# A four-model graph network on one core: a packed table of its own for the attribute pass

## The chip, the cores and the metric

The kernel runs on one core of a Trainium2 chip, as one program. Its engines are TensorE (PE, with its weight loads listed apart as PEld), VectorE (DVE), ScalarE (ACT), GpSimd (POOL) and SyncE (SP), which here only issues DMAs; 16 DMA engines serve all queues. The metric is the device time of one execution in microseconds, median over the runs. DRAM means the chip's off-core memory; everything else named lives in the core's on-chip memory.

## The reference

Four graph networks run one after the other over the same graph of N = 6250 nodes and E = 106250 edges, with 128 features per node; after each the input is added and a layer norm taken.

```python
# L0, 4 layers: agg = segment_sum(x[src], dst);  h = (1+eps) x + agg; two linears with batch norms; x = h + x
# L1:
    neighbor_features = x[col] @ W_T_w.T + W_T_b                 # row, col = src, dst
    temporal_encodings = temporal_features @ T_w.T + T_b         # edge_attr_64: 106250 x 64
    aggregated = jax.ops.segment_sum(messages, row, num_segments=num_nodes)
    return jax.nn.relu(self_features + aggregated)
# L2: ea = silu(edge_attr_16 @ We + be); 4 layers: agg = segment_sum(relu(x[src] + ea), dst); h = x + agg; two linears, norm
# L3: attention over the edges, with Eh = edge_attr_128 @ WE
```

L0 and L2 read the source node and sum at the destination. L1 goes the other way: it reads x at the destination and sums at the source. Since its linears come after the sum, the kernel sums the raw x rows and, beside them, the 64 edge attributes (with two columns of ones for the biases: 66 columns, `AX`).

## The kernel before

**The edge tables.** Edges are sorted into slots by (destination tile, source tile), a tile being 125 nodes. Four slots make a unit; 128 units make a group; there are 272 groups (`GROUPS`), 34816 units, 139264 slots. The stage `scatter` writes one record of `REC` = 328 floats (1312 bytes) per slot into the DRAM table `rec`: Eh (128 floats, `AT_EH`), ea (128, `AT_EA`), the 64 attributes and two ones (66, `AT_A64`), and a few words of node numbers. Units are stored in source order of one kind and read back in another through the index `unit_at`; reading units (not single edges) is what makes one indirect DMA of 128 rows fetch 512 edges.

**An edge pass** (`edges`) has two phases over the 272 groups, and there are nine passes: four "sum" (L0), one "attr" (L1), four "msg" (L2).

- In the *expand phase* DVE builds one-hot matrices (line 1425), PE multiplies them with the node rows (line 803, 8 recorded matmuls a group), ACT copies the result from PSUM to a ring of Q = 8 slots (line 1049), and SP stores each slot to DRAM (line 590). ACT may refill slot q when the store out of it has landed (`stored[q]`). For "sum" and "msg" the store goes to the table `msg_units`, one row of 512 floats per unit. For "attr" it goes into `rec` itself, over the ea column of every record.
- In the *reduce phase* GpSimd, once all stores have landed, gathers one group of units per indirect DMA into a ring of 8 slots (line 706), waiting for `seg_done` before it reuses a slot. DVE builds one-hots (line 1443), PE sums the group (line 820; 8 recorded matmuls), and DVE adds the result (line 1457). For "attr" the gather takes whole records of a unit (4 x 328 floats) and PE makes 8 more recorded matmuls, over the 66 attribute columns (line 823). Those wide slots didn't fit one place, so `att_slot` spreads them: four in the buffer `big`, three in `gath`, one over the tensor `rows`.

Between the passes lie dense stages (linears and norms) that use few DMAs.

**The ea table.** L2 needs ea contiguous. So after the expand phase of the last "sum" pass SP issues 16 DRAM-to-DRAM copies (`COPIES`, line 602) of ea from `rec` into `ea_units`. The "attr" expand phase, which overwrites that column, waits for them (`ea_kept`). In the "msg" reduce phases SP loads ea back, 256 KB a group.

**Order.** Each engine walks the same list of stages (`network`) and waits on `stage_done` between them. SP's DMAs go out in program order on one queue; ACT's and GpSimd's go on two others. In the stage `setup` SP writes a blank record into the tail of `rec` (line 509), and small blanks into `pair_s` and `msg_units`.

Of the kernel before, what the change touches and what calls it, by code (L numbers as in the profile page):

```python
# [71 lines left out]
REC = 328  # L72
AT_EH, AT_EA, AT_A64, AT_META = 0, D, 2 * D, 2 * D + AX
MSG_W = UNIT * D
XT, HT, AC, NA, RE = range(5)


# [130 lines left out]
def program(nc, A):  # L208
    ctx = ExitStack()
    with ctx:  # L210
# [14 lines left out]
        node_row = {w: nc.dram_tensor(f"node_row_{w}", [UNITS], I32) for w in "ds"}  # L225
        msg_units = nc.dram_tensor("msg_units", [UNITS + P, MSG_W], F32).ap()

        tile_row = nc.dram_tensor("tile_row", [4, GCOLS, P], I32).ap()
        key_row = nc.dram_tensor("key_row", [E_PAD], U16).ap()
        dst_tile_row = nc.dram_tensor("dst_tile_row", [E_PAD], U8).ap()  # L230
# [109 lines left out]
        def of_small(shape):  # L340
# [30 lines left out]
            .rearrange("p (g w) -> p g w", w=2)  # L371


        att_re = part_of_big([P, Q // 2, UNIT * REC], RE * NODES_PAD)
        att_gath = gath[:, :, :].rearrange("p r f -> p (r f)")[:, 0:(Q // 2 - 1) * UNIT * REC]\
            .rearrange("p (r w) -> p r w", w=UNIT * REC)
        assert UNIT * REC <= R_AT["v_b2"]


        def att_slot(q):  # L380
            if q < Q // 2:
                return att_re[:, q, :]
            return att_gath[:, q - Q // 2, :] if q < Q - 1 else rows[:, 0:UNIT * REC]
# [27 lines left out]
        pair_made, pair_out, rows_out, src_in = sem("pair_made"), sem("pair_out"), sem("rows_out"), sem("src_in")  # L411
        pair_in, words_made = sem("pair_in"), sem("words_made")
        stored, gathered, ea_in = (sems(k, Q) for k in ("stored", "gathered", "ea_in"))
        row_in = sems("row_in", 2 * Q // RING)
        row_hot, rows_mm, evicted = sem("row_hot"), sem("rows_mm"), sem("evicted")
        onehot_ready, seg_done, seg_added = sem("onehot_ready"), sem("seg_done"), sem("seg_added")
# [70 lines left out]
        unit_ring = gath[:, :, :].rearrange("p r (k f) -> p r k f", f=D)  # L487


        def units_of(way, g):  # L490
            if way == "attr":
                return rec[ds(g * GSLOTS, GSLOTS), AT_EA:AT_EA + D].rearrange("(p j) w -> p j w", j=UNIT)
            return msg_units[ds(g * P, P), :].rearrange("p (j w) -> p j w", j=UNIT)


        @block.sync
        def _(sp):
            def setup(n):

                for w, name in (("d", "dst"), ("s", "src")):  # L500
                    sp.dma_start(key_i[w], A[f"{name}_key"]).then_inc(keys_in, 16)
                sp.dma_start(src_v, A["src_val"]).then_inc(vals_in, 16)
                for dst, src in ((weights[:, :], A["weights"]), (feats[:, :], A["feats"]),
                                 (rows[:, :], A["rows"].partition_broadcast(P)),
                                 (attr_w[:, :], A["attr_w"]),
                                 (nat(NA), A["x"].rearrange("(t p) w -> p t w", p=NT))):
                    sp.dma_start(dst, src).then_inc(loaded, 16)
                sp.wait_ge(blank_made, 1)
                sp.dma_start(rec_units[SURE * P:UNITS + P, :].rearrange("(g p) w -> p g w", p=P),
                             blank.rearrange("p j w -> p (j w)").unsqueeze(1)  # L510
                             .to_broadcast([P, GROUPS + 1 - SURE, UNIT * REC])).then_inc(tail_blank, 16)
                sp.dma_start(pair_s[0:UNITS, :].rearrange("(p g) w -> p (g w)", p=P), pair_blank.rearrange("p g w -> p (g w)"))\
                  .then_inc(zeroed, 16)
                sp.dma_start(msg_units[UNITS:UNITS + P, :].rearrange("p (j w) -> p j w", j=UNIT), blank[:, :, 0:D])\
                  .then_inc(zeroed, 16)

            def prepare():

# [11 lines left out]
            def scatter(n):  # L530
# [21 lines left out]
                sp.wait_ge(zeroed, 16 * 2)  # L552
# [25 lines left out]
            def edges(n, way, l):  # L578
                w = own[way][0]
                base, laps_before = n["edges"] * GROUPS, n["edges"] * TRIPS  # L580
                if way == "attr":
                    sp.wait_ge(ea_kept, 16 * COPIES)

                def lap(i, first, last):
                    for h in range(2):

                        for q in range(Q):
                            g = i * (2 * Q) + h * Q + q
                            sp.wait_ge(evicted, base + g + 1)
                            sp.dma_start(units_of(way, g), unit_ring[:, q, :, :]).then_inc(stored[q], 16)  # L590
                laps(sp, TRIPS // 2, lap)
                if n["edges"] == 0:

                    units_by = pair_s[0:UNITS, :].rearrange("(g p) w -> p g w", p=P)
                    with nc.allow_non_contiguous_dma(reason="one word of each unit"):
                        sp.dma_start(node["s"][:, :].bitcast(I32), units_by[:, :, 0]).then_inc(src_in, 16)
                        sp.dma_start(unit_at["s"][:, :], units_by[:, :, 1]).then_inc(src_in, 16)
                if way == "sum" and l == LAYERS - 1:

                    for k in range(COPIES):  # L600
                        u = slice(k * UNITS // COPIES, (k + 1) * UNITS // COPIES)
                        sp.dma_start(ea_units[u, :].rearrange("u (j w) -> u j w", j=UNIT),
                                     rec[u.start * UNIT:u.stop * UNIT, AT_EA:AT_EA + D]
                                     .rearrange("(u j) w -> u j w", j=UNIT)).then_inc(ea_kept, 16)
                if way == "msg":
                    before_it = n["edges", way]

                    def load_ea(i, first):
                        for q in range(Q):
                            if not first:  # L610
                                sp.wait_ge(msg_sum, before_it * GROUPS + i * Q + q - Q + 1)
                            sp.dma_start(ea_r[:, q, :], ea_units[ds((i * Q + q) * P, P), :]).then_inc(ea_in[q], 16)
                    rolled(sp, TRIPS, load_ea)
# [28 lines left out]
        def _(pool):  # L642
# [51 lines left out]
            def edges(n, way, l):  # L694
                w = own[way][2]
                base, laps_before = n["edges"] * GROUPS, n["edges"] * TRIPS
                units = rec_units if way == "attr" else msg_units
# [12 lines left out]
            def attn(n):  # L710
# [14 lines left out]
        def _(pe):  # L725
# [64 lines left out]
            def edges(n, way, l):  # L790
                _, nat_row, _, _ = own[way]
                base, laps_before = n["edges"] * GROUPS, n["edges"] * TRIPS

                def rows_of(i, first, last):
                    at_ = tiles_of(PE_E, nat_row, i * Q, Q)
# [12 lines left out]
                def sums(i, first, last):  # L808
                    for q in range(Q):
# [6 lines left out]
                        if not (first and q < RING):  # L816
                            pe.wait_ge(seg_added, base + g - RING + 1)
                        for j in range(UNIT):
                            x = att_slot(q)[:, j * REC + AT_EA:j * REC + AT_EA + D] if way == "attr" else unit_ring[:, q, j, :]
                            ins = pe.matmul(ps[:, RING + r, 0:NT], x, hots[:, r, j, :], start=j == 0, stop=j == UNIT - 1)  # L820
                        if way == "attr":
                            for j in range(UNIT):
                                ins = pe.matmul(ps[0:AX, RING + r, P:P + NT],  # L823
                                                att_slot(q)[:, j * REC + AT_A64:j * REC + AT_A64 + AX], hots[:, r, j, :],
                                                start=j == 0, stop=j == UNIT - 1)
                        ins.then_inc(seg_done, 1)
                laps(pe, TRIPS, sums)
# [145 lines left out]
        def _(act):  # L973
# [59 lines left out]
            def edges(n, way, l):  # L1033
                w = own[way][0]
                base, laps_before = n["edges"] * GROUPS, n["edges"] * TRIPS


                def load_rows(i, k, w=w):
# [4 lines left out]
                def keep_rows(i, first, last):  # L1043
                    for h in range(2):
                        for q in range(Q):
                            act.wait_ge(rows_mm, base + i * (2 * Q) + h * Q + q + 1)
                            if not (first and h == 0):
                                act.wait_ge(stored[q], 16 * (laps_before + i * 2 + h))
                            act.activation(unit_ring[:, q, :, :], ps[:, q % RING, :].rearrange("p (k f) -> p k f", f=D),  # L1049
                                           ACT.Copy).then_inc(evicted, 1)  # L1050

                            if q % RING == 0 and not last:
# [194 lines left out]
        def _(dve):  # L1247
# [165 lines left out]
            def edges(n, way, l):  # L1413
                _, _, w, sum_row = own[way]
                base, laps_before = n["edges"] * GROUPS, n["edges"] * TRIPS

                def row_hots(i, first, last):
                    for h in range(2):
# [365 lines left out]
```

## Times and profile before

| | us |
|---|---|
| median of 3 runs | 10575.96 |
| range of the runs | 10571.47 to 10580.74 |
| profiled execution, its time | 10580.74 |
| profiled execution, its span | 10579.0 |

Over the span PE is busy 76%, PEld 67%, DVE 64%, ACT 35%, POOL 47%; the DMAs move 2527.05 MB. These shares are means over stages with different limits, so the phases are read one by one. Phases of the edge passes, from the first to the last start of their matmuls (us from the span's start):

| pass | expand | length | reduce | length |
|---|---|---|---|---|
| sum 0 | 1977.4 to 2232.4 | 255.0 | 2246.0 to 2603.7 | 357.7 |
| sum 1 | 2690.2 to 2949.0 | 258.8 | 2959.0 to 3319.1 | 360.1 |
| sum 2 | 3405.4 to 3656.9 | 251.5 | 3667.0 to 4028.5 | 361.5 |
| sum 3 | 4114.9 to 4367.2 | 252.3 | 4380.6 to 4735.6 | 355.0 |
| attr | 5074.5 to 5380.7 | 306.2 | 5398.4 to 5877.4 | 479.0 |
| msg 0 | 5969.3 to 6220.1 | 250.8 | 6235.5 to 6627.4 | 391.9 |
| msg 1 | 6694.6 to 6947.5 | 252.9 | 6962.8 to 7351.1 | 388.3 |
| msg 2 | 7417.1 to 7672.4 | 255.3 | 7687.8 to 8080.6 | 392.8 |
| msg 3 | 8145.2 to 8398.6 | 253.4 | 8412.1 to 8802.9 | 390.8 |

### The profile page before, as it was taken

To read this page: it belongs to the slowest core of one execution; us is meant where nothing else is said; L and a number is where in the kernel's file an instruction comes from. 1 tells how busy PE (TensorE), PEld (TensorE's weight loads), DVE (VectorE), ACT (ScalarE), POOL (GpSimd) and SP (SyncE) were. 2 spreads that over 40 slices of the span, in tenths; PEclk is the share of its full clock that TensorE was granted. 3 is DMA by queue.
4 is the path that set the end of the run, shared out by engine and by line. 5 is a ranking of instruction groups with operands and counts; after the bars stand their busy time and mean duration, and the time that the engine had idled before them with its cause. 6 is when DMAs were issued, how large, how long until landed. Compare 5 with 4: busy or idle time off the path is not lost.

```text
span 10579.0 us, 217788 instructions
## 1 busy us (share of the span) xinstructions
PE 8067.3 (76%) x56538; PEld 7130.7 (67%) x56539; DVE 6752.5 (64%) x15646; ACT 3739.3 (35%) x7526; POOL 4968.9 (47%) x4705
## 2 busy tenths in 40 slices
PE   4799980588887987883789887887977885677663
PEld 3566760586876977873789886876966865666663
DVE  5577760256566565566456479588597697666665
ACT  0122220320612504304510454644645544444443
POOL 0777777246064171360035037056073173777772
PEclk7555555799998998996899999999999997888885
DMA  8766667895774965990899599697997994666665
GB/s 339 197 211 213 212 197 21 182 266 166 277 224 142 329 197 192 365 364 12 229 342 384 219 357 364 248 358 283 327 358 255 348 366 146 160 162 161 162 153 64
DMA packets 1830029, 2527.05 MB, mean 239 GB/s; under 512 B 523347, under 2 KB 1053109, under 8 KB 1829497
## 3 DMA queue, kind: packets, MB, share of 16 engines
q1 hardware_dynamic: 1292060, 1275.33, 38.7%
q0 software_dynamic: 318912, 1049.17, 30.7%
q10 hardware_dynamic: 218909, 200.87, 6.9%
q8 instruction: 57, 0.93, 0.0%
q14 instruction: 91, 0.75, 0.0%
HBM read 1640.52 MB, written 955.49 MB: 245 GB/s over the span
## 4 chain that ended last, share of the span: by engine, by line
PE 22%; POOL 7%; DVE 7%; issue 6%; ACT 4%; DMA 3%; SPq 2%; DVEq 2%; ACTq 0%; POOLq 0%
PE ps L803 10%; PE ps L820 8%; POOL big L716 7%; DVE gath L1450 3%; ACT gath L1068 3%; PE ps L823 2%; DMA big<-kv_table,src_at 2%; SPq L590 2%; ACT big L1204 1%; DVE heads L1526 0%; DVE gath L1522 0%; PE ps L945 0%; DVEq L478 0%; DMA gath<-msg_units,unit_at_d 0%; DMA big<-rec 0%
## 5 line engine op out<-in xcount | busy, mean ns | idle before, releaser
L706 POOL DMA_INDIRECT gath<-msg_units,unit_at_d x2176 | 2321.4, 1067 | 3373.8 <-DMA msg_units<-gath 2693.0
L820 PE MATMUL ps<-onehot,gath 128*128 128x125 f32 x18224 | 2588.8, 286 | 623.9 <-ACT gath L1068 351.3
L820 PEld LDWEIGHTS ps<-onehot,gath 128*128 128x128 f32 x18224 | 2216.3, 192 | 987.9 <-issue 554.4
L803 PE MATMUL ps<-big,onehot 125*128 x19584 | 2273.3, 278 | 497.2 <-DVE onehot L1425 455.8
L803 PEld LDWEIGHTS ps<-big,onehot 125*128 125x128 f32 x19584 | 2230.7, 193 | 542.5 <-issue 535.3
L1425 DVE TENSOR_SCALAR onehot<-row_b,part 125x512 f32<-125x512 uint8 x2448 | 1188.3, 486 | 1178.0 <-PE ps L803 1129.5
L1049 ACT ACTIVATE gath<-ps 128x512 f32<-128x512 f32 x2448 | 1462.8, 598 | 1310.8 <-PE ps L803 1193.5
L1443 DVE TENSOR_TENSOR onehot<-iota,node_d 128x500 f32<-128x500 f32 x2176 | 1466.3, 674 | 173.8 <-PE ps L820 115.2
L716 POOL DMA_INDIRECT big<-kv_table,src_at x1088 | 1099.0, 1010 | 534.2 <-issue 300.9
L678 POOL DMA_INDIRECT rec<-big,idx_ring x832 | 972.5, 1169 | 281.1 <-issue 244.8
L1457 DVE TENSOR_TENSOR big<-big,ps 128x125 f32 x2448 | 688.9, 281 | 573.4 <-PE ps L820 404.0
L1068 ACT ACTIVATE gath<-gath 128x512 f32<-128x512 f32 x1088 | 685.7, 630 | 930.3 <-DVE gath L1450 930.2
L1120 ACT ACTIVATE big<-ps,feats 128x250 f32 x125 | 53.9, 470 | 2000.3 <-PE ps L885 2000.1
L1450 DVE TENSOR_TENSOR gath<-gath,big 128x512 f32<-128x512 f32 x1088 | 745.1, 685 | 21.4 <-DMA gath<-msg_units,unit_at_d 20.9
L834 PE MATMUL ps<-big,weights 125*128 x2176 | 356.7, 315 | 291.6 <-DVE weights L1499 290.8
L1078 ACT ACTIVATE onehot<-iota,weights 128x125 f32<-128x125 f32 x1088 | 344.7, 388 | 645.6 <-PE ps L845 599.7
L834 PEld LDWEIGHTS ps<-big,weights 125*128 125x128 f32 x2176 | 312.3, 221 | 328.1 <-issue 327.9
L843 PE MATMUL ps<-onehot,gath 128*128 128x125 f32 x2176 | 385.7, 332 | 190.7 <-DVE gath L1538 183.9
L1516 DVE TENSOR_TENSOR gath<-big,ps 128x512 f32<-128x512 f32 x272 | 186.8, 687 | 507.0 <-DMA big<-kv_table,src_at 496.5
L843 PEld LDWEIGHTS ps<-onehot,gath 128*128 128x128 f32 x2176 | 338.2, 237 | 232.6 <-issue 141.3
L706 POOL DMA_INDIRECT big<-rec,unit_at_s x136 | 134.5, 989 | 763.3 <-DMA rec<-gath 664.3
L784 PE MATMUL ps<-weights,big 128*128 128x128 f32 x1664 | 421.0, 433 | 84.6 <-ACT big L1011 54.3
(216 smaller groups left out, 9254.7 us busy)
## 6 DMA issues: line engine op xcount, KB each, us to landing
msg_units<-gath SPq DMA_DIRECT2D x2176, 256.0 KB, 4.8
big<-ea_units SPq DMA_DIRECT2D x1088, 256.0 KB, 4.9
row_b<-node_row_s ACTq DMA_DIRECT2D x544, 256.0 KB, 5.2
ea_units<-rec SPq DMA_DIRECT2D x16, 4352.0 KB, 55.0
rec<-gath SPq DMA_DIRECT2D x272, 256.0 KB, 6.7
big<-rec SPq DMA_DIRECT2D x272, 256.0 KB
big<-in_attr_t SPq DMA_DIRECT2D x208, 256.0 KB
rec<-big SPq DMA_DIRECT2D x1, 43296.0 KB, 154.2
```

The source lines that it names most:

```text
L678: pool.indirect_dma_start(rec, bass.IndirectOffsetOnAxis(ap=idx_ring[:, q, k:k + 1], axis=0), rec_r[:, q, k, :], None).then_inc(rec_out[q] ...
L706: pool.indirect_dma_start(att_slot(q) if way == "attr" else gath[:, q, :], None, units, bass.IndirectOffsetOnAxis(ap=unit_at[w][:, g:g + 1 ...
L716: pool.indirect_dma_start(kv_r[:, q, k, :], None, table["kv"], bass.IndirectOffsetOnAxis(ap=src_at[:, g * PER + k:g * PER + k + 1], axis=0))\
L803: ins = pe.matmul(ps[:, r, c], onehot[0:NT, r, c], big[0:NT, ds(at_[q] + NA * NODES_PAD, D)], start=True, stop=True)
L820: ins = pe.matmul(ps[:, RING + r, 0:NT], x, hots[:, r, j, :], start=j == 0, stop=j == UNIT - 1)
L843: pe.matmul(ps[:, q, 0:NT], sc, hots[:, q, k, :], start=k == 0, stop=k == PER - 1)
L1049: act.activation(unit_ring[:, q, :, :], ps[:, q % RING, :].rearrange("p (k f) -> p k f", f=D), ACT.Copy).then_inc(evicted, 1)
L1068: act.activation(gath[:, q, :], gath[:, q, :], ACT.Relu).then_inc(msg_ready, 1)
L1425: dve.tensor_scalar(onehot[0:NT, r, :].rearrange("p (j u) -> p j u", u=P), row_b[0:NT, (h * Q + q) // RING, q % RING * GSLOTS:(q % RING + ...
L1443: dve.tensor_tensor(hots[:, r, :, :], iota[:, 0:NT].unsqueeze(1).to_broadcast([P, UNIT, NT]), node[w][:, ds(g * UNIT, UNIT)].unsqueeze(2). ...
L1450: dve.tensor_tensor(gath[:, q, :], gath[:, q, :], ea_r[:, q, :], ALU.add).then_inc(msg_sum, 1)
L1457: ins = dve.tensor_tensor(a, a, ps[:, RING + r, 0:NT], ALU.add)
```

## The change

A new DRAM table `att_units` holds, per unit, 512 floats of x and behind them 4 x 66 floats of attributes: `ATT_W` = 776 floats, 3104 bytes a unit. `rec` is no longer written by the "attr" pass and no longer gathered by it.

```diff
+ATT_W = UNIT * (D + AX)
...
+        att_units = nc.dram_tensor("att_units", [UNITS + P, ATT_W], F32).ap()
...
-        att_re = part_of_big([P, Q // 2, UNIT * REC], RE * NODES_PAD)
-        att_gath = gath[:, :, :].rearrange("p r f -> p (r f)")[:, 0:(Q // 2 - 1) * UNIT * REC]\
-            .rearrange("p (r w) -> p r w", w=UNIT * REC)
...
+        att_r = part_of_big([P, Q, ATT_W], RE * NODES_PAD)
+        a64_r = att_r[:, :, MSG_W:].rearrange("p r (k f) -> p r k f", f=AX)
...
-        def units_of(way, g):
-            if way == "attr":
-                return rec[ds(g * GSLOTS, GSLOTS), AT_EA:AT_EA + D].rearrange("(p j) w -> p j w", j=UNIT)
-            return msg_units[ds(g * P, P), :].rearrange("p (j w) -> p j w", j=UNIT)
+        def unit_ring(way):
+            return (att_r[:, :, 0:MSG_W] if way == "attr" else gath[:, :, :]).rearrange("p r (k f) -> p r k f", f=D)
+
+        def unit_table(way):
+            return att_units if way == "attr" else msg_units
...
-                sp.dma_start(rec_units[SURE * P:UNITS + P, :].rearrange("(g p) w -> p g w", p=P),
+                sp.dma_start(rec_units[SURE * P:UNITS, :].rearrange("(g p) w -> p g w", p=P),
                              blank.rearrange("p j w -> p (j w)").unsqueeze(1)
-                             .to_broadcast([P, GROUPS + 1 - SURE, UNIT * REC])).then_inc(tail_blank, 16)
+                             .to_broadcast([P, GROUPS - SURE, UNIT * REC])).then_inc(tail_blank, 16)
...
-                sp.dma_start(msg_units[UNITS:UNITS + P, :].rearrange("p (j w) -> p j w", j=UNIT), blank[:, :, 0:D])\
-                  .then_inc(zeroed, 16)
+                for units, w in ((msg_units, D), (att_units, D + AX)):
+                    sp.dma_start(units[UNITS:UNITS + P, :].rearrange("p (j w) -> p j w", j=UNIT), blank[:, :, 0:w])\
+                      .then_inc(zeroed, 16)
...
-                if way == "attr":
-                    sp.wait_ge(ea_kept, 16 * COPIES)
...
-                            sp.dma_start(units_of(way, g), unit_ring[:, q, :, :]).then_inc(stored[q], 16)
+                            sp.dma_start(units[ds(g * P, P), 0:MSG_W].rearrange("p (j w) -> p j w", j=UNIT),
+                                         ring[:, q, :, :]).then_inc(stored[q], 16)
...
+                if way == "sum":
+
+                    for k in range(l * COPIES // LAYERS, (l + 1) * COPIES // LAYERS):
+                        u = slice(k * UNITS // COPIES, (k + 1) * UNITS // COPIES)
+                        sp.dma_start(att_units[u, MSG_W:].rearrange("u (j w) -> u j w", j=UNIT),
+                                     rec[u.start * UNIT:u.stop * UNIT, AT_A64:AT_A64 + AX]
+                                     .rearrange("(u j) w -> u j w", j=UNIT)).then_inc(a64_kept, 16)
...
                 if way == "msg":
                     before_it = n["edges", way]
+                    sp.wait_ge(ea_kept, 16 * COPIES)
...
+                if way == "attr":
+                    pool.wait_ge(a64_kept, 16 * COPIES)
...
-                        att_slot(q) if way == "attr" else gath[:, q, :], None, units,
+                        ring[:, q, :], None, units,
```

So the attributes reach `att_units` by 16 new DRAM-to-DRAM copies, four after the expand phase of each "sum" pass. The blanks of `setup` change a little: one group less in `rec`, one small table more. PE, ACT and DVE run the same instructions in the same order, with other buffers as operands.

SP's program at the end of the expand phase of the second "sum" pass. Names are destination <- source; the last figures are the shape of the copy, whose last dimension is one contiguous run. Before:

```order
L590 ISA
L590 DMA msg_units<-gath 128x512
L170 REGISTER_ALU
L170 COMPARE_AND_BRANCH
L590 DMA msg_units<-gath 128x512 x32
L170 UNCONDITIONAL_BRANCH
```

and in the changed kernel:

```order
L586 ISA
L586 DMA msg_units<-gath 128x512
L171 REGISTER_ALU
L171 COMPARE_AND_BRANCH
L586 DMA msg_units<-gath 128x512 x16
L599 DMA att_units<-rec 2176x4x66 x4
L586 DMA msg_units<-gath 128x512 x16
L171 UNCONDITIONAL_BRANCH
```

Four copies of 8704 runs of 66 floats now stand between the last stores of this pass and the first stores of the next (of the 32 stores, 16 are the tail of this pass and 16 the head of the next).

The same queue between the last "sum" pass and the "attr" pass, before:

```order
L590 DMA msg_units<-gath 128x512 x16
L602 DMA ea_units<-rec 8704x128 x16
L590 DMA rec<-gath 512x1x128 x16
L170 UNCONDITIONAL_BRANCH
L170 ISA
```

and in the changed kernel:

```order
L586 DMA msg_units<-gath 128x512 x16
L599 DMA att_units<-rec 2176x4x66 x4
L606 DMA ea_units<-rec 8704x128 x16
L586 DMA att_units<-big 128x512 x16
L171 UNCONDITIONAL_BRANCH
```

The "attr" stores were 512 runs of 128 floats each and are 128 runs of 512 floats; the four attribute copies stand ahead of the 16 of ea.

## Rows read from the trace of the kernel before

**Rows 1.** stretch, length, busy PE, PEld, DVE, ACT, POOL; PE clock, DMA share, GB/s

```profile
2690.00:2949.00 259.00, 251.74 (x2176) 247.67 (x2176) 134.31 (x272) 161.92 (x271) 0.00 (x0) 0.99 0.95 337
5075.00:5381.00 306.00, 270.53 (x2176) 255.05 (x2175) 132.90 (x271) 160.79 (x270) 0.00 (x0) 0.99 1.10 282
5969.00:6220.00 251.00, 248.49 (x2174) 245.83 (x2175) 134.21 (x273) 161.82 (x271) 0.00 (x0) 0.99 0.97 348
2959.00:3319.00 360.00, 304.87 (x2175) 263.53 (x2176) 235.35 (x540) 0.00 (x0) 274.80 (x269) 1.00 0.69 197
4381.00:4736.00 355.00, 306.61 (x2176) 264.24 (x2175) 233.36 (x540) 0.00 (x0) 267.28 (x267) 0.99 1.09 381
5398.00:5877.00 479.00, 478.42 (x4348) 478.23 (x4349) 288.49 (x811) 0.00 (x0) 259.84 (x269) 1.00 0.98 380
1800.00:1900.00 100.00, 0.00 (x0) 0.00 (x0) 0.00 (x0) 0.00 (x0) 68.33 (x72) 0.50 2.03 14
```

**Rows 2.** line 803, four expand phases: ns min/median/max, first and last start

```profile
L803 PE MATMUL ps<-big,onehot x2176: 274/275/575, 2690.2 to 2949.0; 125*128 x198
...
L803 PE MATMUL ps<-big,onehot x2176: 275/275/574, 4114.9 to 4367.2; 125*128 x198
...
L803 PE MATMUL ps<-big,onehot x2176: 274/275/574, 5074.5 to 5380.7; 125*128 x198
...
L803 PE MATMUL ps<-big,onehot x2176: 274/275/574, 5969.3 to 6220.1; 125*128 x198
```

**Rows 3.** waits, 5060 to 5390 us: total us, times, longest us

```profile
ACT gath L1049 <- DMA rec<-gath: 79.6, 161, 1.2
...
ACT gath L1049 <- PE ps L803: 30.5, 68, 3.1
```

**Rows 4.** the chain that ended last, inside 5100 to 5370: start, us, what

```profile
5125.47 1.05 SPq L590
5127.82 1.21 SPq L590
```

**Rows 5.** DMA issues: tensors, queue, count, KB each, median us to landing

```profile
msg_units<-gath SPq DMA_DIRECT2D x2176, 256.0 KB, 4.8
...
ea_units<-rec SPq DMA_DIRECT2D x16, 4352.0 KB, 55.0
rec<-gath SPq DMA_DIRECT2D x272, 256.0 KB, 6.7
...
node_row_d<-node_d SPq DMA_DIRECT2D x1, 136.0 KB, 112.2
```

**Rows 6.** lines 820, 823, three reduce phases: ns min/median/max, first and last start

```profile
L820 PE MATMUL ps<-onehot,gath x2176: 274/275/547, 2959.0 to 3319.1; 128*128 128x125 f32 x198
...
L820 PE MATMUL ps<-onehot,gath x2176: 275/275/545, 4380.6 to 4735.6; 128*128 128x125 f32 x198
...
L820 PE MATMUL ps<-onehot,big x1088: 273/275/547, 5398.4 to 5869.5; 128*128 128x125 f32 x182
...
L823 PE MATMUL ps<-onehot,rows x272: 267/270/272, 5414.1 to 5877.4; 128*66 128x125 f32 x136
```

**Rows 7.** line 706, gathers of two reduce phases, and their time to landing

```profile
L706 POOL DMA_INDIRECT gath<-msg_units,unit_at_d x272: 942/946/1448, 2955.5 to 3314.5; - x136
...
DMA to landing us min/median/max: 3.5/3.7/3.9
...
L706 POOL DMA_INDIRECT gath<-msg_units,unit_at_d x272: 940/946/1452, 4374.2 to 4728.3; - x136
...
DMA to landing us min/median/max: 5.4/5.6/6.5
```

**Rows 8.** the SP queue in 4365 to 4740: start, us, what

```profile
4368.52 367.03 SPq L602 DMA_DIRECT2D ea_units<-rec  x16
```

**Rows 9.** the GpSimd queue in 5378 to 5410: start, us, what

```profile
5393.61 0.94 POOL L706 DMA_INDIRECT big<-rec,unit_at_s  x1 [664.32 <-DMA rec<-gath]
```

**Rows 10.** what the SP queue waited for in 0 to 350

```profile
SPq L523 <- DMA rec<-big: 1.3, 1, 1.3
```

More of the change, by code:

```diff
@@ L371, in program @@
             .rearrange("p (g w) -> p g w", w=2)
-        att_re = part_of_big([P, Q // 2, UNIT * REC], RE * NODES_PAD)
-        att_gath = gath[:, :, :].rearrange("p r f -> p (r f)")[:, 0:(Q // 2 - 1) * UNIT * REC]\
-            .rearrange("p (r w) -> p r w", w=UNIT * REC)
[L377 to L383, printed above, removed]
+        att_r = part_of_big([P, Q, ATT_W], RE * NODES_PAD)
+        a64_r = att_r[:, :, MSG_W:].rearrange("p r (k f) -> p r k f", f=AX)
         ea_r = part_of_big([P, Q, MSG_W], HT * NODES_PAD)
@@ L413, in program @@
         stored, gathered, ea_in = (sems(k, Q) for k in ("stored", "gathered", "ea_in"))
+        a64_kept = sem("a64_kept")
         row_in = sems("row_in", 2 * Q // RING)
@@ L485, in program @@
         PASSES = ("sum",) * LAYERS + ("attr",) + ("msg",) * LAYERS
-        unit_ring = gath[:, :, :].rearrange("p r (k f) -> p r k f", f=D)
-        def units_of(way, g):
-            if way == "attr":
-                return rec[ds(g * GSLOTS, GSLOTS), AT_EA:AT_EA + D].rearrange("(p j) w -> p j w", j=UNIT)
-            return msg_units[ds(g * P, P), :].rearrange("p (j w) -> p j w", j=UNIT)
+        def unit_ring(way):
+            return (att_r[:, :, 0:MSG_W] if way == "attr" else gath[:, :, :]).rearrange("p r (k f) -> p r k f", f=D)
+        def unit_table(way):
+            return att_units if way == "attr" else msg_units
         @block.sync
@@ L551, in scatter @@
                 sp.wait_ge(rows_moved, 32)
-                sp.wait_ge(zeroed, 16 * 2)
+                sp.wait_ge(zeroed, 16 * 3)
                 sp.wait_ge(loaded, 16 * (5 + PER))
@@ L580, in edges @@
                 base, laps_before = n["edges"] * GROUPS, n["edges"] * TRIPS
-                if way == "attr":
-                    sp.wait_ge(ea_kept, 16 * COPIES)
+                ring, units = unit_ring(way), unit_table(way)
                 def lap(i, first, last):
@@ L696, in edges @@
                 base, laps_before = n["edges"] * GROUPS, n["edges"] * TRIPS
-                units = rec_units if way == "attr" else msg_units
+                ring, units = att_r if way == "attr" else gath, unit_table(way)
                 if w == "s":
                     pool.wait_ge(src_in, 16 * 3)
+                if way == "attr":
+                    pool.wait_ge(a64_kept, 16 * COPIES)
                 for q in range(Q):
@@ L792, in edges @@
                 base, laps_before = n["edges"] * GROUPS, n["edges"] * TRIPS
+                ring = unit_ring(way)
                 def rows_of(i, first, last):
@@ L818, in sums @@
                         for j in range(UNIT):
-                            x = att_slot(q)[:, j * REC + AT_EA:j * REC + AT_EA + D] if way == "attr" else unit_ring[:, q, j, :]
-                            ins = pe.matmul(ps[:, RING + r, 0:NT], x, hots[:, r, j, :], start=j == 0, stop=j == UNIT - 1)
+                            ins = pe.matmul(ps[:, RING + r, 0:NT], ring[:, q, j, 0:D], hots[:, r, j, :],
+                                            start=j == 0, stop=j == UNIT - 1)
                         if way == "attr":
                             for j in range(UNIT):
-                                ins = pe.matmul(ps[0:AX, RING + r, P:P + NT],
-                                                att_slot(q)[:, j * REC + AT_A64:j * REC + AT_A64 + AX], hots[:, r, j, :],
+                                ins = pe.matmul(ps[0:AX, RING + r, P:P + NT], a64_r[:, q, j, :], hots[:, r, j, :],
                                                 start=j == 0, stop=j == UNIT - 1)
@@ L1035, in edges @@
                 base, laps_before = n["edges"] * GROUPS, n["edges"] * TRIPS
+                ring = unit_ring(way)
                 def load_rows(i, k, w=w):
@@ L1048, in keep_rows @@
                                 act.wait_ge(stored[q], 16 * (laps_before + i * 2 + h))
-                            act.activation(unit_ring[:, q, :, :], ps[:, q % RING, :].rearrange("p (k f) -> p k f", f=D),
+                            act.activation(ring[:, q, :, 0:D], ps[:, q % RING, :].rearrange("p (k f) -> p k f", f=D),
                                            ACT.Copy).then_inc(evicted, 1)
@@ L1415, in edges @@
                 base, laps_before = n["edges"] * GROUPS, n["edges"] * TRIPS
+                ring = unit_ring(way)
                 def row_hots(i, first, last):
```

## The prediction

> **What bounds the kernel now.** I first cut the nine edge passes into their phases by the first and last start of the matmuls of lines 803 and 820, then read busy time and DMA share of each phase, then its waits. Eight of the nine expand phases look alike: the quickest takes 250.8 us and the slowest 258.8 us [rows 2], the other six lie between (table in the profile section), mean 253.75 us. In them PE is busy 248.49 of 251 us [rows 1]: TensorE sets the pace. The attr expand phase, from 5074.5 to 5380.7 [rows 2], takes 306.2 us, though its matmuls have the same count and the same 275 ns. PE is busy only 270.53 of 306 us there, the DMA share is 1.10 and yet only 282 GB/s move, against 337 and 348 GB/s in the others [rows 1]. The waits say who is late: ScalarE waits 79.6 us in 161 places for the stores into `rec`, more than for PE (30.5 us) [rows 3], and the chain runs through SP's store line, piece after piece [rows 4]. These stores carry the same 256 KB as those to `msg_units`, but land after 6.7 instead of 4.8 us [rows 5]; they are cut into runs of 512 bytes, the others into runs of 2048.
>
> The sum reduce phases are paced otherwise: PE is busy 304.87 of 360 us, GpSimd 274.80 and the DMA share is 0.69 [rows 1]. GpSimd issues 272 gathers of 946 ns plus a gap between them [rows 7], about 1.3 us a group. The attr reduce phase is purely PE's: 478.42 of 479 us busy [rows 1], twice the matmuls, although its DMA share of 0.98 at 380 GB/s is close behind.
>
> **The change, part by part.** The sum is made against the profiled execution, 10580.7 us (span 10579.0 and 1.7 around it).
>
> *The attr stores.* 272 stores of 512 runs become 272 stores of 128 runs of 2048 bytes, the form of the other eight passes; their issue order is unchanged. What is late next is PE. I take the mean of the eight, 253.75 us: 306.2 - 253.75 = 52.5 us saved. The new rows lie 3104 bytes apart instead of back to back, which no row shows. Bounds: the quickest neighbour (-55), and, since the neighbours already have shares of 0.95 and 0.97 where 1.10 is the most an expand phase reaches [rows 1], some 5% stretch if the runs cost a little more each (266 us, -40).
> The Trainium skill (DMA: Bandwidth & Descriptors, section How a descriptor splits into AXI transactions) says that a run that doesn't start on a 256-byte boundary also pays for the bytes between that boundary and its start. By my estimate from that page rows at a 3104-byte step start 112 bytes past a boundary on average, 67.5 beats for 64. If the stores alone grew by that 5%, the phase would still be PE's; it moves no term.
>
> *The handover of attr.* From the last expand matmul (5380.7) to the first reduce matmul (5398.4) [rows 2, 6] are 17.7 us: the first gather is issued at 5393.6, when the last store has landed [rows 9]. With nothing behind the stores the handover takes 10.0 us (sum 1: 2949.0 to 2959.0), with the ea copies behind them 13.4 us (sum 3: 4367.2 to 4380.6) [rows 2, 6]. Nothing is queued behind the attr stores: about 10.7 us with the larger first gather, 7 us saved (3 to 8).
>
> *The attr reduce phase.* Gathers shrink from 5248 to 3104 bytes a unit and PE's work stays. PE idles less than 1 us in it, so I take 1 us saved (0 to 3). The DMA gain is worth nothing here.
>
> *The attribute copies.* Per sum pass four DRAM-to-DRAM copies of 8704 runs of 264 bytes, 34816 runs. The nearest row is the ea copy: 8704 runs of 512 bytes, 16 of them issued over 367.03 us [rows 8], 22.9 us each, beside the gathers. Four such are 92 us of a reduce phase of some 357 us; the other end is the 4-byte store of `node_row_d`, also 34816 runs, 112.2 us to landing [rows 5]. Either way they end inside the phase, and SP has nothing else to do until the next pass. What they cost is what they take from the gathers. In sum 3, ea copies lie beside the whole phase: DMA share 1.09 instead of 0.69 [rows 1], gathers land in 5.6 instead of 3.7 us [rows 7]. The phase is not longer for it: 355.0 us against 360.1 [rows 6]. The ring holds 8 gathers, some 10 us of work, so 2 us more latency hide. I take 0 for the steady part, in all four passes (-3 to +8 each). The handovers of sum 1 and sum 2, which now also have copies queued behind the last stores, should rise from 10.0 to 13.4 us: 7 us lost (0 to 10). Sum 0 has loads of `pair_s` there already (13.6 us by the table of phases), sum 3 the ea copies.
> In sum 3 the ea copies come about 92 us later. They end near 4830 to 4870, beside dense stages; their old waiter starts at 5074 and their new one, the ea load behind the first msg expand phase, at 6220. Hidden.
>
> *The removed wait on ea and the new one on the attributes.* SP's wait for ea ahead of the attr stores held nothing, since the last copy was issued by 4735.6. The new wait of GpSimd is met over 500 us early. Behind it stands the first attr gather, for which PE waits; without that cover it would cost microsecond for microsecond.
>
> *The blanks.* SP's chain in the setup ends in the blank of `rec`, for which it waits 1.3 us [rows 10]. That blank loses 656 KB of 43296, and one of 388 KB is added behind: between -1.3 and +2 us, I take 0.
>
> Sum: -52.5 - 7 - 1 + 7 = -53.5, hence 10527.2 for an execution like the profiled one. That one is the slowest of the three shown; the median lies 4.8 us below, so the forecast for the median is 10522 us, 0.5% faster. A change within 0.2% (21 us, 10555 to 10597) is what this measurement can't tell from none.
>
> **The rivals.**
> 1. *The small writes stall the gathers; slower.* The attribute copies write 264-byte runs to DRAM, and the only small DRAM writes in the trace are dear: while the 4-byte ones run, the DMA share is 2.03 at 14 GB/s [rows 1]. If they fill the engines so for 112 us of each sum reduce phase, GpSimd's gathers run at half pace there, and since GpSimd's own issue leaves no room to catch up, 56 us are lost a pass: 4 x 56 = 224, and 10576 + 224 - 53.5 = 10746 us. It decides from 53.5 / 4 = 13.4 us a pass. Against it: the ea copies, and the 512-byte stores into `rec`, move 282 GB/s or more with starts just as odd.
> The Trainium skill's DMA: Bandwidth & Descriptors (section Specifications) asks for at least 512 bytes a run and says that below this the engine reads, modifies and writes. By that rule these copies behave like the 4-byte ones, and this rival's time follows; this case's trace has no 264-byte DRAM write, so it neither agrees nor disagrees.
> 2. *The attr stores stay late.* Rows 3104 bytes apart are no better than the strided ones. The waits would stay with the stores and only the smaller run count help: the phase at 280 to 306 us, 10548 to 10576. For it: the neighbours' DMA share is already 0.97. Against: what set attr apart from its neighbours was the number of runs, at equal bytes, and that falls to theirs.
> 3. *The copies help, as in sum 3.* That phase is 5 us shorter than that of sum 1 with DMAs beside it, which may be chance. If it is the copies that do it, sum 0 to 2 gain up to 5 us each for the part they cover, and the handovers lose nothing: 10522 - 7 - 10 = 10505.
>
> **How the numbers follow.** Forecast with its own spread (10508 to 10545): 0.77. Rival 3: 0.08. Rival 2: 0.07, half of it still over 0.2% faster. Rival 1: 0.08, of which 0.065 slower, 0.01 within 0.2% and 0.005 still faster, by how much of it comes. Faster: 0.77 + 0.08 + 0.035 + 0.005 = 0.89; same 0.035 + 0.01 = 0.045; slower 0.065. The range runs from rival 3 to the edge of rival 2 with 5 us a pass lost to the copies: 10500 to 10550.
>
> **What would show it.** Right: the attr expand phase at 251 to 262 us with ScalarE's waits on stores near nothing and PE busy as in the neighbours; attr handover near 11 us; attr reduce phase still 476 to 479 us with its DMA share well below 0.98; sum reduce phases at 353 to 363 us with the attribute copies landed within some 120 us of their start. Wrong: gathers in sum 0 to 2 that land after 8 us or more and a PE that waits on them, sum reduce phases over 370 us, or an attr expand phase in which ScalarE still waits for stores.

## The result: 2.3% slower, where 0.5% faster was forecast

| | before | changed |
|---|---|---|
| median, us | 10577.5 (4 runs) | 10818.19 (4 runs, 10807.36 to 10831.54) |
| ratio to before, 95% interval | 1 | 1.0229 (1.0217 to 1.0242) |

The time lies outside the range of 10500 to 10550, and near the first rival's 10746 us. The profiled execution of the changed kernel is a quick one (span 10774.1 us, 195.1 more than before), so the phases below add up to less than the medians differ. Phases as in the table of before:

| pass | expand | handover | reduce | before: expand, handover, reduce |
|---|---|---|---|---|
| sum 0 | 256.2 | 14.1 | 422.6 | 255.0, 13.6, 357.7 |
| sum 1 | 255.2 | 23.3 | 415.5 | 258.8, 10.0, 360.1 |
| sum 2 | 255.1 | 22.9 | 420.2 | 251.5, 10.1, 361.5 |
| sum 3 | 255.1 | 24.8 | 411.9 | 252.3, 13.4, 355.0 |
| attr | 247.7 | 11.6 | 478.4 | 306.2, 17.7, 479.0 |

The attr pass gains 65.2 us (58.5 in the expand phase, 6.1 in the handover, 0.6 in the reduce phase), more than the forecast's 60.5. The four sum reduce phases lose 235.9 us and their handovers 38.0. The sum expand phases are 4.0 us longer together, and the rest of the program is 17.6 us shorter in this execution (235.9 + 38.0 + 4.0 - 65.2 - 17.6 = 195.1).

First the changed kernel's stretches, with the columns of [rows 1]: sum 1's reduce phase up to 3180 and from there on, then the attr expand and reduce phases.

```profile
3029.00:3180.00 151.00, 82.47 (x544) 80.28 (x545) 58.48 (x134) 0.00 (x0) 67.16 (x67) 0.75 1.19 175
3180.00:3445.00 265.00, 227.46 (x1634) 197.33 (x1633) 176.24 (x406) 0.00 (x0) 200.48 (x197) 1.00 0.70 198
...
5346.00:5594.00 248.00, 246.82 (x2176) 245.47 (x2176) 133.23 (x272) 161.90 (x271) 0.00 (x0) 0.99 1.00 352
5605.00:6084.00 479.00, 478.61 (x4352) 478.48 (x4352) 290.10 (x814) 0.00 (x0) 267.79 (x269) 1.00 0.75 225
```

The attr phases are as forecast: PE busy 246.82 of 248 us where [rows 1] had 270.53 of 306, and in the reduce phase the DMA share falls from 0.98 to 0.75 with nothing to gain from it. The loss is in the first row: in 151 us only 67 gathers are issued, 2.25 us each, against 197 in the 265 us after it, 1.35 us each. The kernel before, in the first 151 us of the same phase:

```profile
2959.00:3110.00 151.00, 128.01 (x913) 111.29 (x914) 98.85 (x228) 0.00 (x0) 116.06 (x115) 0.99 0.70 199
```

There 115 gathers are issued and PE is busy 128.01 us, against 82.47 in the changed kernel. The granted clock is 0.99 before and 0.75 in the changed kernel.

Then the SP queue in 3004 to 3450, and the gathers' time to landing in 3029 to 3180, and in 3200 to 3440:

```profile
3007.19 127.31 SPq L599 DMA_DIRECT2D att_units<-rec  x4
...
DMA to landing us min/median/max: 11.3/12.4/13.2
...
DMA to landing us min/median/max: 3.5/3.7/3.9
```

The four attribute copies occupy the queue for 127 us, and each lands only 94.1 us (median) after its issue, so they last until about 3180; for as long as they run, a gather lands after 12.4 us instead of 3.7. The ring of 8 slots covers some 10 us. Beside the ea copies it was 5.6 us [rows 7]. Who waits, in 3029 to 3180:

```profile
PE ps L827 <- DMA gath<-msg_units,unit_at_d: 91.4, 12, 23.1
POOL gath L713 <- PE ps L827: 80.2, 35, 8.8
```

and in 2959 to 3110 of the kernel before:

```profile
PE ps L820 <- DMA gath<-msg_units,unit_at_d: 19.4, 31, 9.7
```

(The longest wait of each, 23.1 and 9.7 us, is the handover and ends where the stretch begins.) The waits form a circle: PE waits for gathers, GpSimd for the slots that PE frees, and the slow link is the time that a gather takes to land. PE's waits for gathers fill all of its idle time in the stretch (91.4 - 23.1 is 68.3, and 68.3 + 82.47 is 150.8 of 151). The lower clock has a small part at most: the 8 matmuls of a group take 1.21 us there and 1.11 after it (82.47 us for 544 matmuls, 227.46 for 1634), while the step from gather to gather grows by 0.90 us.

### The profile page after: what moved, and what is told of

Read it like the earlier page. It is cut to its first block, busy times and chain, and to the rows that moved or that the text cites. A ratio compares the mean times of both kernels' runs of the same rounds, so it can differ in the third digit from the quotient of the medians.

```text
span 10774.1 us, 217805 instructions
## 1 busy us (share of the span) xinstructions
PE 8040.4 (75%) x56538; PEld 7164.2 (66%) x56539; DVE 6746.2 (63%) x15646; ACT 3738.2 (35%) x7526; POOL 4968.2 (46%) x4705
## 4 chain that ended last, share of the span: by engine, by line
PE 23%; DVE 7%; POOL 7%; issue 6%; ACT 4%; DMA 3%; DVEq 1%; ACTq 0%; POOLq 0%; SPq 0%
PE ps L811 12%; PE ps L827 8%; POOL big L723 6%; DVE gath L1459 3%; ACT gath L1076 3%; PE ps L831 2%; DMA big<-kv_table,src_at 2%; ACT big L1212 1%; DMA big<-rec 1%; DVE heads L1535 0%; DVE gath L1531 0%; DVE gath L1547 0%; PE ps L952 0%; DVE big L1720 0%; DVE stats L1675 0%
## 5 line engine op out<-in xcount | busy, mean ns | idle before, releaser
L827 PE MATMUL ps<-onehot,gath 128*128 128x125 f32 x17408 | 2509.4, 293 | 869.4 <-ACT gath L1076 350.9
L827 PEld LDWEIGHTS ps<-onehot,gath 128*128 128x128 f32 x17408 | 2183.2, 199 | 1195.6 <-issue 788.2
L1057 ACT ACTIVATE gath<-ps 128x512 f32<-128x512 f32 x2176 | 1299.3, 597 | 1167.3 <-PE ps L811 1165.6
L713 POOL DMA_INDIRECT big<-att_units,unit_at_s x272 | 271.3, 998 | 799.6 <-DMA att_units<-big 600.1
L850 PE MATMUL ps<-onehot,gath 128*128 128x125 f32 x2176 | 387.2, 333 | 188.2 <-DVE gath L1547 182.0
L850 PEld LDWEIGHTS ps<-onehot,gath 128*128 128x128 f32 x2176 | 339.8, 238 | 228.2 <-issue 130.4
```

The source lines that it names most:

```text
L713: pool.indirect_dma_start(ring[:, q, :], None, units, bass.IndirectOffsetOnAxis(ap=unit_at[w][:, g:g + 1], axis=0)).then_inc(gathered[q], 16)
L827: ins = pe.matmul(ps[:, RING + r, 0:NT], ring[:, q, j, 0:D], hots[:, r, j, :], start=j == 0, stop=j == UNIT - 1)
L850: pe.matmul(ps[:, q, 0:NT], sc, hots[:, q, k, :], start=k == 0, stop=k == PER - 1)
L1057: act.activation(ring[:, q, :, 0:D], ps[:, q % RING, :].rearrange("p (k f) -> p k f", f=D), ACT.Copy).then_inc(evicted, 1)
```

## The experiments

The place of the loss was plain; open was what makes these copies dear when the ea copies, with the same number of runs a copy and twice the bytes, cost nothing. Three theories: A, runs under 512 bytes are slow; B, DRAM writes that begin or end inside a line (an aligned block of memory, of a size to be found) are slow; C, any copy beside the gathers is. All variants keep the new attr pass and alter the copies or the row layout of `att_units`. In the kind that starts with 512-byte pieces two slots of the gather ring lie in `gath` again. Boundaries are counted from the start of the DRAM table (where the tables themselves begin isn't on record). Diffs show the lines that matter; "..." marks what is left out.

### Same bytes, longer runs

```diff
-                        sp.dma_start(att_units[u, MSG_W:].rearrange("u (j w) -> u j w", j=UNIT),
-                                     rec[u.start * UNIT:u.stop * UNIT, AT_A64:AT_A64 + AX]
-                                     .rearrange("(u j) w -> u j w", j=UNIT)).then_inc(a64_kept, 16)
+                        sp.dma_start(att_units[u, MSG_W:], rec_units[u, 0:UNIT * AX]).then_inc(a64_kept, 16)
```

> The changed kernel, with each attribute copy moving the first 264 floats of every unit's record block (one run of 1056 bytes a unit) in place of its four 66-float attribute pieces: same bytes, same place, a quarter of the runs; the attribute sums are then of other columns. Theory A (the small runs are what costs, each a fixed time at the DMA engines): the sum reduce phases come back from 412-423 us to 355-362 us, the handovers to 10-14 us, total 10577 - 60 = about 10515 us. Theory B (DRAM writes that begin or end inside a line cost, whatever the size): a quarter of the runs has a quarter of the ends, so 14 us a phase stay, about 10580 us. Theory C (any DRAM-to-DRAM copy beside the gathers costs): unchanged, about 10815 us.

Measured: 10512.99 us, ratio 0.9953 (0.9936 to 0.997); reduce phases 357.7, 354.6, 372.5 and 358.1 us. Theory C falls: copies of these bytes in this place don't cost what the small runs cost (only sum 2's phase is longer than before, 372.5 against 361.5 us, and why stays open). The run doesn't part A from B: B's 10580 us counted the ends of these runs as bad, but runs of 1056 bytes at a 3104-byte step have them on 32-byte boundaries.

### Run length against boundaries

```diff
-ATT_W = UNIT * (D + AX)
+ATT_W = 1024
+MO, PITCH, SO, CW, CO = 512, 128, 200, 128, 56
...
-                        sp.dma_start(att_units[u, MSG_W:].rearrange("u (j w) -> u j w", j=UNIT),
-                                     rec[u.start * UNIT:u.stop * UNIT, AT_A64:AT_A64 + AX]
+                        sp.dma_start(att_units[u, MO:MO + UNIT * PITCH].rearrange("u (j w) -> u j w", j=UNIT)[:, :, 0:CW],
+                                     rec[u.start * UNIT:u.stop * UNIT, SO:SO + CW]
                                      .rearrange("(u j) w -> u j w", j=UNIT)).then_inc(a64_kept, 16)
...
```

`CW` is the piece in floats, `SO` where it starts in the record, `ATT_W` the row; the other variants of this kind alter these numbers alone.

> The changed kernel with 1024 floats a unit in att_units: behind the 512 of x lie four pieces of 128 floats, each holding the last 56 floats of ea, the 66 attributes and 6 words behind them, copied in runs of 512 bytes that start on 512-byte boundaries in att_units. The attr expand phase uses the old ring; six gather slots lie in big, two in gath. Same number of runs as the changed kernel, twice the bytes. Theory A (a threshold in run length lies between 264 and 512 bytes): sum reduce phases 353-362 us as beside the ea copies, attr expand 250-256, attr reduce 477-480, total about 10520 us, faster than both kernels. Theory B (partial lines): the same, since no write ends inside a line. Theory C (any copy, or the number of runs at any length): no better than the changed kernel, 10800 us or more.

> As the variant with 512-byte pieces, but pieces of 80 floats: runs of 320 bytes, 832 floats a unit, so that each write starts on a 64-byte boundary and covers whole 64-byte lines. Theory A (what is under 512 bytes is slow): sum reduce phases stay at 410-420 us, total about 10810 us. Theory B (only writes that begin or end inside a line are slow): 355-362 us, total about 10520 us.

> As the variant with 512-byte pieces, but pieces of 130 floats: runs of 520 bytes, 1032 floats a unit, so that writes are over 512 bytes but begin and end at odd multiples of 8 bytes. Theory A (size alone): sum reduce phases 355-362 us, total about 10520 us. Theory B (partial lines at both ends): sum reduce phases stay at 410-420 us, total about 10810 us.

Measured: 512 bytes 10486.71 us, ratio 0.9934 (0.9917 to 0.995); 320 bytes 10513.68 us, 0.9958 (0.9942 to 0.9975); 520 bytes 10797.07 us, 1.0226 (1.0209 to 1.0243). Runs of 320 bytes are fast and runs of 520 slow: with 520 the reduce phases take 419.3 to 436.5 us, somewhat more than B's 410 to 420. Theory A falls both ways, and B stands. Sum 1's reduce matmuls and its four copies on the SP queue, for 512 bytes:

```profile
L834 PE MATMUL ps<-onehot,gath x2176: 274/275/547, 2945.2 to 3299.8; 128*128 128x125 f32 x198
...
2933.79 73.11 SPq L605 DMA_DIRECT2D att_units<-rec  x4
```

and for 520 bytes:

```profile
L834 PE MATMUL ps<-onehot,gath x2176: 274/275/572, 3033.7 to 3453.0; 128*128 128x125 f32 x198
...
3012.38 157.44 SPq L605 DMA_DIRECT2D att_units<-rec  x4
```

and the copies of the 320-byte variant:

```profile
2933.28 58.58 SPq L605 DMA_DIRECT2D att_units<-rec  x4
```

From 512 to 520 bytes, eight bytes more a run double the copies' stay in the queue, from 73 to 157 us, and lengthen the phase from 354.6 to 419.3 us.

### Which boundary, and on which side

> Pieces of 72 floats: runs of 288 bytes, 800 floats a unit. The writes into att_units begin and end at multiples of 32 bytes, every second one at an odd multiple of 32. Theory B32 (a write is cheap if both ends lie on 32-byte boundaries): sum reduce phases 353-362 us, total about 10500 us. Theory B64 (64-byte boundaries are needed; every piece has one bad end): about half of the 57 us a phase stay, total about 10640 us or more.

> Pieces of 68 floats: runs of 272 bytes, 784 floats a unit. The writes begin and end at multiples of 16 bytes; three ends in four are off the 32-byte boundaries of the case before only by 16 (each second boundary between pieces). Theory B32: half the ends are bad, so some 20-40 us a phase stay, total 10600-10700 us. Theory B16 (16 bytes are enough): sum reduce phases 353-362 us, total about 10500 us.

> As the variant with 320-byte runs, but each piece read two floats further ahead in the record, so that the DRAM reads begin and end at odd multiples of 8 bytes while the writes stay on 64-byte boundaries. If only the writes count: as that variant, sum reduce phases 356-362 us, total about 10510 us. If reads count too: sum reduce phases 380 us or more, total over 10600 us.

Measured: 288 bytes 10491.9 us, 0.9935 (0.9919 to 0.9952); 272 bytes 10628.16 us, 1.0065 (1.0048 to 1.0082); source off 10495.35 us, 0.9943 (0.9925 to 0.996). So for these writes 32-byte boundaries are enough, 16-byte ones are not (four of the eight ends of a unit's runs are off), and reads that begin 8 bytes off a boundary cost nothing that shows. The rows for 288 bytes:

```profile
L834 PE MATMUL ps<-onehot,gath x2176: 274/275/547, 2950.9 to 3310.3; 128*128 128x125 f32 x198
...
2938.34 58.74 SPq L605 DMA_DIRECT2D att_units<-rec  x4
```

for 272 bytes, fewer bytes and 43 us more in the queue:

```profile
L834 PE MATMUL ps<-onehot,gath x2176: 274/275/572, 2971.8 to 3361.4; 128*128 128x125 f32 x198
...
2953.43 102.02 SPq L605 DMA_DIRECT2D att_units<-rec  x4
```

and for reads that start 8 bytes off, as quick as 288:

```profile
2924.43 58.92 SPq L605 DMA_DIRECT2D att_units<-rec  x4
```

### Short reads, whole writes

```diff
-                        sp.dma_start(att_units[u, MSG_W:].rearrange("u (j w) -> u j w", j=UNIT),
-                                     rec[u.start * UNIT:u.stop * UNIT, AT_A64:AT_A64 + AX]
-                                     .rearrange("(u j) w -> u j w", j=UNIT)).then_inc(a64_kept, 16)
+                        if k:
+                            sp.wait_ge(a64_kept, 16 * k)
+                        sp.dma_start(a64_b, rec[u.start * UNIT:u.stop * UNIT, AT_A64:AT_A64 + AX]
+                                     .rearrange("(p g j) w -> p g j w", p=P, j=UNIT)).then_inc(a64_in, 16)
+                        sp.wait_ge(a64_in, 16 * (k + 1))
+                        sp.dma_start(att_units[u, MSG_W:].rearrange("(p g) w -> p g w", p=P),
+                                     a64_b.rearrange("p g j w -> p g (j w)")).then_inc(a64_kept, 16)
...
```

> The changed kernel with each of the 16 attribute copies in two steps: the 66-float pieces are loaded from rec into on-chip memory (runs of 264 bytes, read from DRAM), and from there stored in runs of 1056 bytes into att_units, which begin and end at multiples of 32 bytes. The layout of att_units is unchanged; SP waits between the steps, and the end of a sum pass waits for its four. If only writes with ends off the boundaries cost, the 264-byte reads are cheap: sum reduce phases 353-365 us, total about 10515 us. If short reads cost as well: 400 us or more a phase, total over 10700 us.

Measured: 10522.65 us, ratio 0.9964 (0.9951 to 0.9976), reduce phases 360.7 to 366.5 us. The same 264-byte pieces are read from DRAM and the same table results. The writes differ, and so do the way through on-chip memory and the waits between the steps; but short reads are cheap here, and shifted reads were cheap in direct copies. Both runs together put the price on the write side.

### The slow copies, away from the gathers

```diff
+                    sp.wait_ge(seg_added, base + GROUPS)
                     for k in range(l * COPIES // LAYERS, (l + 1) * COPIES // LAYERS):
```

> The changed kernel with its 264-byte copies untouched, but issued by SP only when the last group of the pass's reduce phase has been added, so that they run beside the dense stages, not beside the gathers. If the loss is one of gathers that share the DMA engines with slow writes: sum reduce phases 355-362 us again and handovers 10-13.6 us. The four copies alone should then take some 110-130 us, and only 86 us of dense work follow sum 0 to 2, so the first stores of the next expand phase queue behind the rest: 30-45 us each in three places, total about 10620 us. If the copies cost their time wherever they stand: about 10810 us.

Measured: 10608.55 us, ratio 1.0058 (1.0041 to 1.0075). The reduce phases are back at 358.9 to 369.0 us, the handovers of sum 1 to 3 at 10.0 to 10.3, and the next expand phases take 286.1, 280.6 and 281.6 us. The queue, and the waits in 2668 to 2956:

```profile
2582.56 90.06 SPq L600 DMA_DIRECT2D att_units<-rec  x4
```

```profile
ACT gath L1058 <- DMA msg_units<-gath: 29.2, 1, 29.2
PE ps L812 <- ACT gath L1058: 27.1, 1, 27.1
```

One wait of 29.2 us: the first stores stand in the queue behind the rest of the copies. The copies are slow without gathers beside them too (90 us on the queue, where harmless ones take 59 beside gathers). So what they cost the kernel depends on what runs beside them: some 70 us a pass beside the gathers, some 29 here. The ea copies moved along with them, up to 5171.9 us, and so reach into the attr expand phase (5156.7 to 5426.8), which takes 270.1 us.

### Nearly every end off, and the stores with them

> Pieces of 67 floats: runs of 268 bytes, 780 floats or 3120 bytes a unit, so that now also the 2048-byte stores of the attr expand phase, from on-chip memory, begin and end at an odd multiple of 16 in every second unit. Ends at multiples of 4 bytes make 7 of 8 boundaries bad: sum reduce phases 405-420 us. If the rule holds for stores from on-chip memory too, but each bad end costs about the same time, the attr stores (half of 128 a group, two bad ends each) add far less than the 512 pieces of a copy: attr expand phase 253-275 us. Total 10770-10830 us.

Measured: 10749.56 us, ratio 1.0189 (1.0172 to 1.0206); reduce phases 406.9 to 419.5 us, attr expand phase 252.3 us. The reduce phases come out as expected, the total 20 us below the 10770 to 10830 expected. The attr stores, half of whose rows now lie 16 bytes off, cost the kernel nothing visible: they land after 5.1 us (median) against 4.7 in the 288-byte and 272-byte variants, and their PE-bound phase covers that. Whether the difference is due to the ends stays open.

### The change, mended

```diff
-ATT_W = UNIT * (D + AX)
+AW = REC - AT_A64
+ATT_W = UNIT * (D + AW)
...
-                                     rec[u.start * UNIT:u.stop * UNIT, AT_A64:AT_A64 + AX]
+                                     rec[u.start * UNIT:u.stop * UNIT, AT_A64:AT_A64 + AW]
```

> The changed kernel with one number altered: each attribute piece is 72 floats (66 and the 6 behind them in the record), so runs of 288 bytes and 800 floats a unit; the ring stays where the changed kernel has it. By the 32-byte theory the sum reduce phases take 355-363 us, the handovers 13-14, the attr expand phase 248-256, total about 10495 us, 0.6% faster than before. If the older placement of the ring in gath had a part in the earlier variants' speed: 10540 us or more.

Measured: 10505.57 us, ratio 0.9942 (0.993 to 0.9954), faster than both kernels; reduce phases 359.1, 355.6, 361.3 and 356.8 us. Twenty-four bytes more a piece are worth some 2.9% here (1.0229 against 0.9942). The 10540 us or more, expected if the place of the ring had a part in it, didn't come. The 512-byte and 288-byte variants give 0.9934 and 0.9935; these intervals overlap, and don't rank the three. Its rows for sum 1, with the gathers' time to landing in 2938 to 2985, beside the copies:

```profile
L828 PE MATMUL ps<-onehot,gath x2176: 274/275/547, 2937.5 to 3293.1; 128*128 128x125 f32 x198
...
2925.53 56.84 SPq L600 DMA_DIRECT2D att_units<-rec  x4
...
DMA to landing us min/median/max: 5.9/6.3/6.7
```

and the gathers of the 272-byte variant in 2972 to 3060:

```profile
DMA to landing us min/median/max: 7.6/8.8/10.1
```

So harmless copies delay a gather as well, from 3.7 to 6.3 us, but the ring's 10 us cover that. At 272 bytes the slowest gathers reach what the ring covers, and at 264, with 12.4 us, all of them exceed it.

All copies side by side, for sum 1 (ends off: of the 8 ends of a unit's four runs, how many lie off a 32-byte boundary in `att_units`):

| run, bytes | ends off | four copies on the queue, us | reduce phase, us |
|---|---|---|---|
| 1056 (one a unit) | 0 of 2 | 31 | 354.6 |
| 512 | 0 | 73 | 354.6 |
| 320 | 0 | 59 | 358.3 |
| 320, source off by 8 | 0 | 59 | 358.4 |
| 288 | 0 | 59 | 359.4 |
| 272 | 4 | 102 | 389.6 |
| 268 | 7 | 120 | 406.9 |
| 264 | 6 | 127 | 415.5 |
| 520 | 6 | 157 | 419.3 |

The loss grows with the ends that are off, but not in proportion (268 against 264 bytes). The law between stays open, and so does what the memory does with such a write; the runs show only that it is dear.

What "off the boundary" means stays open in two ways. In each dear variant the length of a run is no multiple of 32 bytes either; no copy has runs whose length is a multiple of 32 bytes and whose start isn't. And where one run of a unit ends off, the next begins in the same 32 bytes, so what is dear may be two writes that meet in one block, and not each partial write. A row of the kernel before hints at the second: there GpSimd alone scatters runs of 8 bytes by index, 128 an issue, into `pair_s`.

```profile
1900.00:1960.00 60.00, 0.00 (x0) 0.00 (x0) 0.00 (x0) 0.00 (x0) 40.48 (x43) 0.50 0.05 1
```

By my estimate from this row that is 9 ns of one DMA engine a write (60 us x 16 engines x 0.05, over 43 x 128 writes), where the 4-byte stores of [rows 1], side by side in memory, come to some 100. It is a hint and no test. Whichever reading holds, the cure is the one tested: start at a multiple of 32 bytes and make each run a multiple of 32 bytes long.

## Why the prediction was wrong, step by step

- *The attr stores:* right in kind and size. 52.5 us forecast, 58.5 in the profiled execution; 50.6 to 55.0 in the variants that issue the copies in the same place. The rows at a 3104-byte step, which no row had shown, did no harm that shows: the stores land after 5.4 us (4.9 in the 1056-byte variant, which has the same rows; 4.8 at a step of 4096), where the 512-byte runs took 6.7. ScalarE's 79.6 us of waits for stores [rows 3] are gone.
- *The handover of attr:* 7 us forecast, 6.1 measured, and 11.6 to 11.7 us long in every run.
- *The attr reduce phase:* 1 us forecast, 0.6 measured, with the DMA share down to 0.75.
- *The handovers of sum 1 and 2:* forecast to rise to 13.4 us. With harmless copies they take 12.2 to 13.9 us, as forecast; with the slow ones 23.3 and 22.9.
- *The attribute copies:* the step that failed. I took 0 us for their steady part, from the ea copies of sum 3, and it was 59 us a pass. That row was near in place, in kind and in run count. It wasn't near in one thing the code shows: the ea writes begin and end at multiples of 512 bytes and the attribute writes at multiples of 8. The bound of +8 us a pass came from the same row, so it fell with it. My other row, the 4-byte store with a share of 2.03 at 14 GB/s [rows 1], was the one with such ends, and it was the nearer neighbour: it gave 56 us a pass, against 59 measured, plus 9.5 in the handovers.
- *Rival 1* therefore had the right mechanism, small writes that slow the gathers. That its 56 us lie so near to 59 is partly luck: it took half the pace for 112 us, and the trace shows 67 gathers for 115 over 151 us, at a DMA share of 1.19 and not 2.03. Its total of 10746 us falls 72 short. It also called the 4-byte stores the only small DRAM writes in the trace; the 8-byte scatters into `pair_s` run beside them and cost little. Its argument against, that the 512-byte stores into `rec` had "starts just as odd", was false: they start at multiples of 32 bytes (records of 1312 bytes, offset 512).
- *The Trainium skill's rule* of at least 512 bytes a run (DMA: Bandwidth & Descriptors, section Specifications) would have given the right sign here, for a reason that the runs don't bear out: runs of 288 bytes cost nothing that shows and runs of 520 do. The same page (section How a descriptor splits into AXI transactions) counts in beats of 32 bytes. For writes the runs agree with that grain (288 bytes against 272); reads that start 8 bytes off a boundary cost nothing that shows (358.4 against 358.3 us).
- *The waits and the blanks:* ea moved later, hidden as forecast; the setup ended no later (the first expand phase starts at 1971.3 instead of 1977.4 us).

## What to carry to other kernels

Before a copy into DRAM is priced by its neighbours in a trace, work out where each run begins and ends in the destination; if that isn't a multiple of 32 bytes, a row with aligned ends is no bound for it, as it wasn't here. Packing a table tight can be the dear choice; here rounding each piece up from 264 to 288 bytes took the kernel from 1.0229 to 0.9942 of the time before. And where a loop is fed by a ring of gathers, ask not only how many bytes a neighbour moves but how long a gather will take beside it, against what the ring covers: here 12.4 us stood against some 10, and 6.3 us were harmless.

## What was unexpected of the hardware

DRAM-to-DRAM copies whose runs have ends off the 32-byte boundaries of their destination hold up the gathers of another queue: landing rises from 3.7 to 12.4 us (6.3 beside copies of 288-byte runs), while the copies' own rate falls to less than half (127 us for 264-byte runs, 59 for 288). The granted TensorE clock is 0.75 in that stretch, a mean between its levels of 1.2 and 2.4 GHz, where PE is busy 82.47 of 151 us; before, with PE busy 128.01 us, it was 0.99. DRAM reads of 264 bytes, or of 320 starting 8 bytes off, show no such cost (reduce phases of 360.7 to 366.5 and of 358.4 us).
